# The down weights without a bfloat16 copy in DRAM

### Which function is being tuned?

```python
def _L0_ffn_ref(x, gate_w, up_w, down_w, gate_s, up_s, down_s):
    g = jnp.einsum('th,ih->ti', xf, gate_w) * gate_s
    u = jnp.einsum('th,ih->ti', xf, up_w) * up_s
    hdn = jax.nn.silu(g) * u
    out = jnp.einsum('ti,hi->th', hdn, down_w) * down_s

xn = _layernorm(x, axis=-1)
s = _L0_attn_ref(xn, ...)
g = _silu(_L0_ffn_ref(xn, ...))
x = x + s * g
```

### What was edited?

The DRAM tensor of the bfloat16 copy, the 44 transfers that filled it, its semaphore and the wait on it go. The resident blocks and the streams are read from the float32 weights in DRAM, and the transfer that loads them rounds them to bfloat16. Sizes of tiles, slots, order of issue and the other waits stay as they are.

```diff
--- before.py
+++ after.py
@@ -49,7 +49,6 @@
 NPC = 6
 NHP = 11
 NSB = 5
-NROW_PIECES = NIC // 4
 DCOLS = NIC * 512
 NGO = 4
 NXW = 8
@@ -203,7 +202,6 @@
     spq_h = dram("sp_q", [NG, NH, 128, 512], BF16, "Internal")
     spg_h = dram("sp_g", [S, E], BF16, "Internal")
     spo_h = dram("sp_o", [16, 128, PIECE], BF16, "Internal")
-    wdb_h = dram("wd_b", [4, 128, DCOLS], BF16, "Internal")
     bst_h = dram("b_st", [4, 6], F32, "Internal")
     xnh_h = dram("sp_xn", [128, NEC * 1024], BF16, "Internal")
     mst_h = dram("m_st", [4, 20], F32, "Internal")
@@ -325,7 +323,7 @@
         fP = sem("fP"); fA = sem("fA"); fC = sem("fC"); fW = sem("fW"); fX = sem("fX")
         fSi = sem("fSi"); fH = sem("fH"); xnS = sem("xnS"); xnL = sem("xnL")
         fD = sem("fD"); dT = sem("dT"); dV = sem("dV"); gE = sem("gE")
-        dA = sem("dA"); dB = sem("dB"); dC = sem("dC"); dO = sem("dO"); wC = sem("wC")
+        dA = sem("dA"); dB = sem("dB"); dC = sem("dC"); dO = sem("dO");
         bresL = [sem(f"bresL_{i}") for i in range(9)]; sL = [sem(f"sL{i}") for i in range(NSB)]
         b11L = [sem(f"b11L{i}") for i in range(NPC)]
         gS = [sem(f"gS{i}") for i in range(NGO)]
@@ -569,13 +567,6 @@
                 for i in range(NSLOT):
                     gpsimd.wait_ge(aX, (12, 13, 14, 15, 16, 16)[i])
                     load_piece(i)
-                def cast_down(n):
-                    o = n // NROW_PIECES * 128 * DCOLS + n % NROW_PIECES * PIECE
-                    gpsimd.dma_start(
-                        out=_ap(wdb_h, o, [[DCOLS, 128], [1, PIECE]]),
-                        in_=_ap(wd_h, o, [[DCOLS, 128], [1, PIECE]]),
-                    ).then_inc(wC, 16)
-
                 def cast_output(n):
                     o = n * 128 * PIECE
                     gpsimd.dma_start(
@@ -585,7 +576,7 @@
 
                 def down_source(d, i, h, j):
                     o = (d % 2 + 2 * h) * 128 * DCOLS + (NROW * i + 4 * j) * 512
-                    return _ap(wdb_h, o, [[DCOLS, 128], [512, chunks(j)], [1, 512]])
+                    return _ap(wd_h, o, [[DCOLS, 128], [512, chunks(j)], [1, 512]])
 
                 def load_b22(d, j):
                     half = d // 2
@@ -635,7 +626,7 @@
                         o = (d % 2 + 2 * h) * 128 * DCOLS + (NROW * i + 2 * hp) * 512
                         gpsimd.dma_start(
                             out=bstr[:, n % NSB * 1024:(n % NSB + 1) * 1024],
-                            in_=_ap(wdb_h, o, [[DCOLS, 128], [1, 1024]]),
+                            in_=_ap(wd_h, o, [[DCOLS, 128], [1, 1024]]),
                         ).then_inc(sL[n % NSB], 16)
 
                 def down_half(half):
@@ -664,13 +655,8 @@
                 for i in range(NSLOT, P_F + F_HALF):
                     piece_used(gpsimd, i - NSLOT)
                     load_piece(i)
-                    if i < NSLOT + 20:
-                        cast_down(i - NSLOT)
-                    elif i < NSLOT + 20 + 72 and i % 3 == 0:
-                        cast_down(20 + (i - NSLOT - 20) // 3)
                     if P_F <= i < P_F + 80 and i % 5 == P_F % 5:
                         cast_output((i - P_F) // 5)
-                gpsimd.wait_ge(wC, 16 * 4 * NROW_PIECES)
                 down_half(0)
                 for i in range(P_F1, P_F1 + NSLOT):
                     gpsimd.wait_ge(dT, 4 * (14 if i % NSLOT in (4, 5) else 13))
```

### Where does the old version spend its time?

How to read it: one execution, slowest core, us unless ns; L and a number is a source line. 1 busy time by engine, 2 the same in 40 slices (tenths; PEclk the granted TensorE clock), 3 DMA queues, 4 the chain that set the end, 5 groups by cost and what they waited for, 6 DMA issues and landing times.

```text
span 2733.9 us, 39143 instructions; the slowest of 8 cores (2723.4 to 2733.9 us)
## 1 busy us (share of the span) xinstructions
PE 2662.2 (97%) x12920; PEld 1196.9 (44%) x12920; DVE 1986.8 (73%) x2431; ACT 901.2 (33%) x1143; POOL 296.6 (11%) x558
## 2 busy tenths in 40 slices
PE   6999999999999999999899999999999899999998
PEld 3444444444444444444344444444444344443443
DVE  7588886677777776778777777776777235787884
ACT  3455551222222221010222222220010765666770
POOL 0000000111111102221000000002221000000000
PEclk9999999999999999999999999999999999999999
DMA  9966665799999847554545445435458548344237
GB/s 256 222 111 101 108 102 111 106 139 133 136 132 134 114 76 199 146 169 118 102 85 93 84 86 93 83 76 172 148 158 206 158 127 237 121 129 131 84 98 219
DMA packets 154547, 362.47 MB, mean 133 GB/s; under 512 B 24944, under 2 KB 70128, under 8 KB 151792
## 3 DMA queue, kind: packets, MB, share of 16 engines
q0 software_dynamic: 66208, 242.26, 47.6%
q1 hardware_dynamic: 88144, 117.71, 14.5%
HBM read 453.22 MB, written 77.60 MB: 194 GB/s over the span
## 4 chain that ended last, share of the span: by engine, by line
PE 92%; DMA 2%; DVE 2%; ACT 1%; issue 1%; DVEq 1%; SPq 0%; ACTq 0%; POOLq 0%
PE f_ps L1071 38%; PE d_ps L1027 18%; PE u_ps L986 13%; PE w_ps L1203 5%; PE sc L1118 4%; PE o_ps L1161 4%; PE fin L1203 2%; PE vps L927 2%; PE sm_ps L1178 1%; ACT pt L1439 1%; PE sc L1101 1%; PE sc L1108 1%; DMA xt<-x 1%; DVEq L1771 1%; PE u_sum L949 1%
## 5 line engine op out<-in xcount | busy, mean ns | idle before, releaser
L1071 PE MATMUL f_ps<-xs,w 128*128 128x512 bf16 x2112 | 485.6, 379 | 0.0
L986 PE MATMUL u_ps<-xn,ring 128*128 128x512 bf16 x1664 | 370.9, 379 | 0.0
L1439 ACT ACTIVATE pt<-sc,st_bneg 128x1024 bf16<-128x1024 f32 (+1 forms) x320 | 298.1, 983 | 167.7 <-PE sc L1118 84.1
L1071 PE MATMUL f_ps<-xs,ring 128*128 128x512 bf16 x1408 | 337.2, 383 | 14.5 <-ACT snap L1366 10.3
L1071 PE MATMUL f_ps<-xn,w 128*128 128x512 bf16 x1408 | 318.3, 379 | 0.0
L1071 PEld LDWEIGHTS f_ps<-xs,w 128*128 128x128 bf16 x2112 | 207.0, 98 | 250.4 <-issue 2.2
L986 PEld LDWEIGHTS u_ps<-xn,ring 128*128 128x128 bf16 x1664 | 161.1, 98 | 196.2 <-issue 4.5
L1027 PE MATMUL d_ps<-bring,aring 128*128 128x512 bf16 x1056 | 229.1, 379 | 2.1 <-DVE bring L1747 2.0
L1071 PEld LDWEIGHTS f_ps<-xs,ring 128*128 128x128 bf16 x1408 | 138.4, 99 | 184.2 <-issue 21.1
L1071 PEld LDWEIGHTS f_ps<-xn,w 128*128 128x128 bf16 x1408 | 137.8, 98 | 166.1
L1203 PE MATMUL w_ps<-oring,ob 128*128 128x512 bf16 x768 | 186.8, 379 | 0.6 <-DVE ob L1873 0.6
(11 more groups left out here) (153 smaller groups left out, 3363.2 us busy)
## 6 DMA issues: line engine op xcount, KB each, us to landing
ring<-wg POOLq DMA_DIRECT2D x88, 512.0 KB, 8.3
ring<-wu POOLq DMA_DIRECT2D x88, 512.0 KB, 8.3
bstr<-wd_b POOLq DMA_DIRECT2D x176, 256.0 KB, 4.6
oring<-sp_o POOLq DMA_DIRECT2D x64, 512.0 KB, 6.3
wd_b<-wd POOLq DMA_DIRECT2D x44, 512.0 KB, 11.6
xt<-x SPq DMA_DIRECT2D x16, 1024.0 KB, 7.7
xw<-x SPq DMA_DIRECT2D x64, 256.0 KB, 4.4
y<-xw SPq DMA_DIRECT2D x64, 256.0 KB, 3.9
```

The lines of the kernel that those rows point to most:

```text
L986: mm = tensor.matmul(ups[:, po + q * 512:po + (q + 1) * 512], ring_ap(pc, ec * 128, 128), xn[:, ec * S + hh * 1024 + q * 512: ec * S + hh ...
L1071: mm = tensor.matmul(fps[:, bank * 512:(bank + 1) * 512], product_weights(n, k, ec), product_tokens(k, ec), start=(ec == 0), stop=(ec == 7))
L1439: scalar.activation(pt[:, (k % 3) * 2048 + a * 1024: (k % 3) * 2048 + a * 1024 + n], sc[:, a * 1024 + lo:a * 1024 + lo + n], AF.Exp, bias= ...
```

### How fast was the old version?

| | before |
|---|---|
| time, median of 3 runs | 2733.99 us |
| the profiled execution: its own time | 2735.45 us |
| the profiled execution: span of the slowest core | 2733.9 us |
| span of the eight cores | 2723.4 to 2733.9 us |
| TensorE matmul busy | 2662.2 us (97%) |
| VectorE busy | 1986.8 us (73%) |
| ScalarE busy | 901.2 us (33%) |
| GpSimd's DMA queue, share of 16 engines | 47.6% |
| read from HBM / written | 453.22 MB / 77.60 MB |

### What happened to the run time?

The edit cost 1.6% of the run time.

The changed kernel takes 2779.65 us (median of four runs, 2778.75 to 2779.86) against 2733.99 us before (median of three): 45.7 us more, a ratio of 1.0164 with a 95% interval of 1.0152 to 1.0176. All times and ratios here leave out runs in which cores were held at a lower clock, one of four before (2735.25 us is the median with it) and all but one of the last kernel of the experiments, which so has no ratio. The spans of the cores run from 2756.5 to 2778.0 us, where they ran from 2723.4 to 2733.9 us: the median core became 35.7 us slower and the slowest 44.1 us, so part of the loss is a wider spread between the cores.

A forecast was written before the change was run, and what follows sets the result against it. TensorE was taken to set the time where the change acts. Copy removal counted 0 us and late loads 0 to 28 us over two stages, taken as 12: 2734 + 12 = 2746 us, 8 times in 10 between 2731 and 2785 us.

The forecast's parts named there:

- The removal of the copies is worth 0 us: From 540 to 920 us, removing 44 copies to DRAM gains 0 us, as TensorE is busy throughout.
- Latency alone costs nothing; rate may.: Down-stage streams: five buffers and four sums ahead let a load be late by about 14 us; rate may cost.
- The stage is late by 0 to 8 us: First three products of each down stage: 10.2 MB need 57 to 76 us, making the stage 0 to 8 us late.
- 12 us of head start: Start of a down stage: loads have about 12 us besides the 56 us of matmuls of the first three products.
- Blocks and streams that meet in the second round: Second round of each down stage: blocks and streams meeting there may add up to 6 us.
- The slower end: Down stages: eight cores casting get about 110 GB/s each, 37 us lost twice, about 2808 us; slower by over 2%: 0.14.

The follow-up runs named there:

- the last kernel of the experiments: On the changed kernel, three b11 blocks issued behind the streams of M7 and both reloads of x after the first four gate stores; one time, 2757.89 us.

### Why the time went up by 46 us, and where the prediction was short

The time went from 2733.99 to 2779.65 us. The main cause: the loads that round to bfloat16 cost the DMA engines twice the time per delivered byte (155 GB/s for full engines, 317 GB/s before, in the same 58 us of one core), and they come in a burst. A down stage has two steps of seven products, in the order M5, M3, M7, M1, M6, M2, M4; its weights come as resident blocks of up to 512 KB and as streams of 256 KB, and VectorE adds or subtracts these into the sums that most products read. In the first step the blocks, the streams of M3 and M7 and, in the first stage, a reload of x (two transfers of 1 MB) meet in engines that are then full. The first stream of M7 stands at the end of that line, behind three blocks that M1, the product after M7, is the first to need, and TensorE stands still before M7: 12.1 us in the first stage and 9.2 us in the second on one core. With the same transfers in another order, those three blocks behind the streams of M7, the kernel took 2758.36 us, 21.3 us less.

The rest is in part the same shortage further on. With that order and the reload of x put off as well, M7 began on time in both stages, and the first stage was still 14.8 us longer than before (median of eight cores), from waits for the sums of later products; on one core VectorE's sums for M6 sat 10.3 us until streams landed.

The prediction was 2746 us (2731 to 2785 us), within 2% as likeliest; measured were 2779.65 us. The direction and the place were right, the size was not: 12 us were forecast and 45.7 us came. The terms of its sum reach 28 us, so 2762 us at most; that the time lies within the stated range, and the change within 2%, is owed to the width of the range and not to the sum; in that sense it was luck.

- *The removal of the copies is worth 0 us, since TensorE is full while they run.* Borne out in that nothing was gained: with the copies kept and all loads read from float32 the kernel took 2772.58 us, no longer than without them. The DMA share from 540 to 920 us fell from 0.99 to 0.59, and the first down stage began at 1030.70 us before and 1031.06 us after on the same core.
- *Latency alone costs nothing; rate may.* Not contradicted: with all streams cast but the blocks read from the bfloat16 copy, the streams landed in 8.1 us instead of 4.6 us, and the kernel took 2747.46 us, 12.8 us more than before. How much of that is latency was not separated: the DMA share from 1028 to 1086 us was 0.98 there on core 5.
- *The stage is late by 0 to 8 us: 10.2 MB at 134 to 178 GB/s against 56 us of matmuls and 12 us of head start.* This term failed; M7 began 17.2 us late on core 5 in the first stage and 15.1 us late in the median of the cores. First, the rate was given to the weights alone. The reload of x and a smaller load run on the same DMA engines and took 19.3% of them from 1028 to 1086 us, so the weights came at 130 GB/s (7.52 MB in 58 us), below both ends of the assumed range. With the reload of x put off, the kernel took 2770.71 us, 8.9 us less. Second, the deadline was taken at the end of three products. The order of issue sets an earlier one: by the first sum of M7, 7.6 MB must have landed, six blocks (2.88 MB), twelve streams (3.15 MB) and three more blocks (1.57 MB). Without waits M7 would have begun some 38 us after M5, near 1069 us, 49 us after the first of these loads was issued (1019.7 us); the first sum of M7 began at 1085.34 us. That deadline asks for 155 GB/s, little more than the 150 GB/s of the prediction's own sum (10.2 MB in 56 and 12 us), but 1.57 MB of it are not needed yet, and putting them behind the streams of M7 gave back 21.3 us. Third, the head start was worth less than 12 us of full rate: from 1016 to 1031 us the DMA share was 0.58 and 91 GB/s were moved, since five of the six blocks were issued only from 1023 us on.
- *Blocks and streams that meet in the second round (the second step) may add up to 6 us in each stage.* Nearly right in size: the second step became 7.2 us longer in the first stage and 2.6 us in the second (medians of eight cores); on core 5 the waits for the sums of M6 (the largest there) were 3.9 and 2.2 us.
- *The slower end: if casting loads get only 110 GB/s on each core, the 33 MB of a stage take 37 us too long, twice.* This was not what happened: the weights came at 130 GB/s in the full 58 us of core 5, and behind the first step a stage lost only 7.2 and 2.6 us more (medians). Its bytes are off too: a stage loads 34.6 MB (88 streams and 24 blocks), not 33 MB.
- *Not in the sum: the clock after the wait.* From 1072 to 1086 us TensorE was busy for 1.89 of 14 us, and the granted clock of that stretch was 0.66, between its two levels of 1.2 and 2.4 GHz; from 1086 to 1145 us it was 0.97. The 264 matmuls from M7 on took 59.01 us there, and 57.14 us before: 1.9 us more, and 2.4 us more in the second stage.

For core 5 the terms nearly close. In the first stage 25.3 us were added: waits of 12.1, 3.9, 3.6, 1.3 and 1.2 us (22.1 us, where there were 1.1 us before) and 1.9 us of clock. In the second 15.5 us were added: waits of 9.2, 2.2 and 1.1 us (0.6 us before) and 2.4 us of clock.

The Trainium skill's page "DMA: Bandwidth & Descriptors" says in its rules for kernel authors that spreading DMAs over the issuing engines does not help bandwidth, because all run on the same 16 DMA engines and interleave. This trace agrees: the reload of x, issued by SyncE, landed after 33.5 us where it had taken 14.2 us, though nothing on its own queue had changed.

What stays open is whether the DMA engines or the DRAM that the cores share set the pace of the full stretch. Reads there come to about 17.7 MB (twice 7.52 MB and 2.62 MB) in 58 us, 304 GB/s on one core. The same page of the Trainium skill, in its specifications, gives about 358 GB/s as HBM's limit for each core; the 304 GB/s stay below it, though in the kernel before the first 1.45 us of the same stretch moved 421 GB/s on core 5. A rounding packet of 4,096 written bytes took 324 ns there in the median, as in the second gate and up stage, but 425 ns in the mean against 363 ns, so something slowed part of the packets. Also open is the rest of the growth outside the down stages, 2.4 us on core 5.

### What carries over to other kernels?

Work that overlapped with a full TensorE was free here, even at a DMA share of 0.99; before such work is moved, look at the DMA share of the stretch that it moves to, by stage and not over the span (the whole program's GpSimd queue share even fell, from 47.6% to 44.2%, as the kernel lost 45.7 us). For a burst, list all transfers of all queues in the order of issue up to the first one that TensorE will need, and hold that sum against the time until then; a sum over the weights alone misses what else is in the line. Where such a wait appears, try the order of issue first: three blocks issued later gave back 21.3 of 45.7 us here at no cost in bytes.

### What did the runs show of the hardware beyond what was expected?

- Rounding in the load is paid by the bytes read: 317 GB/s of delivered weights for full engines without it, and 155 GB/s with it, in the same 58 us of the same core. In the packet records of core 5 after the change a rounding packet of 4,096 written bytes (8,192 read) has a median of 324 ns, and a plain float32 packet of 8,192 bytes, from the loads of x at the start, 322 ns.
- Costs of loads do not add up: casting the blocks alone cost 4.6 us, the streams alone 12.8 us, both 45.7 us. A full share does not tell the cost either: from 1028 to 1086 us on core 5 it was 0.98 with the streams cast and 1.03 with both, and the wait before M7 was 4.7 and 12.1 us.
- A wait of TensorE for loads costs more than its length: about 2 us of lower clock followed each of the two waits of 9 to 12 us.
